# One attention tile added in every turn, maxima ahead of the bias, and an expert's first weights rounded by columns over two turns

## The chip, the cores and the metric

The kernel runs on one core of a Trainium2 chip. The metric is the device time of one execution in microseconds (us). A core has five engines that run side by side and meet only at semaphores: TensorE (PE, matrix products; its weight loads are shown as PEld), VectorE (DVE), ScalarE (ACT), GpSimd (POOL, which here also issues the transfers that gather, scatter and add) and SyncE (SP, which issues plain transfers).

## The reference, cut to what matters

The input is x of 8 x 1024 rows of 256 numbers. Rows are normalised; the result is x plus an attention part plus a mixture-of-experts part.

```python
xn = _layernorm(x)
# attention: 16 heads of 16, causal, a window of 64 keys
q, k, v = heads(xn @ wq + bq), heads(xn @ wk + bk), heads(xn @ wv + bv)
q, k = _rmsnorm(q, qn_w), _rmsnorm(k, kn_w)
scores = where(invalid, -inf, q @ k.T / 4)       # + a constant per row, which a softmax drops
attn_out = softmax(scores) @ v  -> @ wo + bo
# experts: each row goes to its 2 best of 8; the pairs are sorted by expert and cut into 8 equal chunks
topk_vals, topk_idx = top_k(xn @ Wr.T, 2)
h  = gelu(chunks[e] @ W1[e])     # 2048 rows x 256 -> 1024
eo = h @ W2[e]                   # -> 256
ffn_out = zeros.at[row].add(eo * weight)
result = x + attn_out + ffn_out
```

## The kernel before

**Tiles and turns.** The 8192 rows are 64 tiles of 128. After a prologue (normalising, routing, sorting, writing the normalised rows to memory; some 134 us) come 64 turns, written as `turn(...)` once on each engine. Turn i does the attention of tile i and the expert work of unit i, a unit being 256 sorted (row, expert) pairs; the first product with W1 and parts of the attention of unit and tile i + 1 are done ahead in the same turn. An expert has 8 turns (UE = 8), so its weights change every 8 turns. Single precision products are made of three products of rounded halves (high x high, high x low, low x high), so every weight piece is rounded by ACT (`weights_hi`, the high half) and subtracted by DVE (`weights_lo`, the low half).

**Order on PE in a turn** (from `turn` under `@block.tensor`): `scores` (L1170), the q/k projection of the next tile (L1028 into attn_ps), the transposes of the gathered rows (L1114), the 48 products with W2 (`expert_pair`, L1185), `hidden(i + 1, 0)` (L1128, 12 products), the transposes of the exponentials (L1192), `hidden` 1 and 2, the transposes of the inverse sums (L1200), the products with v (L1213), small transposes (L1071, L1120), eight of the twelve products of `hidden` 3, the v projection (`project_v`, L1028 into scores_ps), the last four products of `hidden` 3, the output projection. hidden_ps has two banks, used in turn: `hidden(u, 2)` waits until ACT has taken the result of `hidden(u, 0)` (`gelu`, L556 and L557).

**Order on DVE:** masks merged into the scores (`merge_blocks`, L908), the bias of q and k (`bias_qk`, L754), the maxima (`maxima`, L913), low halves (`split`, L806; `rows_lo`, L795), sums of squares (L758), the root (L770 to L772), the experts' rows times their factors (`expert_rows`, L919), the masked weights (L924), the inverse sums, then `attention_rows` (L947, L950), `keep_k`, `attention_lo`, `values` (L790, L791), `residual` (L960, which gives `acc_done`). Low halves of weights are slotted in: piece 3 in an expert's first turn, pieces 0 and 1 (together) and 2 in the turn before its first. **ACT:** the exponentials (L590, they wait for the maxima), the two functions of `gelu`, copies. In an expert's last turn ACT first rounds pieces 0 and 1 of the next expert, then goes on to the exponentials.

**The output in memory.** It begins as a copy of x (L268). Three kinds of accumulating transfers go to it, all issued by POOL: `add_rows(0)` and `add_rows(1)` (L417), which scatter the experts' rows of the unit, two transfers each, and `add_attention` (L422), which adds finished attention tiles from xn_all. An accumulating transfer reads, adds and writes, so the three kinds are kept apart by waits: `add_rows(0)` of a turn lands before `add_rows(1)` is issued, and that lands before the next turn's `places_second` (L412) and what follows. `add_attention` is called in the first turn of each expert from the second expert on, for the eight tiles of the expert before (1024 KB), in the very last turn for seven tiles (896 KB), and once at the end for one tile (128 KB). In a turn with `add_attention`, POOL puts the gather of the rows two units ahead before `add_rows(0)`, which waits for the attention tiles to land; in the others it follows it. Between these, POOL squares q and k (L376), applies the root (L382) and copies a tile (L372).

**Weights.** SP brings four pieces of 512 KB an expert into the two halves of `raw`. Pieces 0 and 1 are the two row blocks of W1 (`w_piece`, `h1[:, k, :]`), pieces 2 and 3 the two halves of W2. A piece is loaded when the low halves of the piece before it in the same half of `raw` are made.

## Time and profile before

| what | value |
|---|---|
| median of 3 runs | 1426.64 us (1425.39 to 1430.2) |
| profiled execution, its own time | 1425.1 us |
| its span, first to last instruction | 1423.4 us |
| PE busy, instructions | 1320.7 us (93%), 15410 |
| PEld | 1232.8 us (87%) |
| DVE | 1116.5 us (78%) |
| ACT | 1061.4 us (75%) |
| POOL | 854.2 us (60%) |
| mean granted TensorE clock | 0.969 of full speed |
| transfers of finished attention tiles | 7 of 1024 KB (9.8 us to landing), 1 of 896 KB (9.0 us), 1 of 128 KB |
| POOL waiting for the experts' rows to land (places_second, places_first) | 55.7 us in 57 waits, 19.9 us in 8 |

PE has work for 93% of the span, and everything else is to keep it from waiting. The scores products (L1170) open each turn, so their starts are the clock of the kernel: the distance from one to the next is the length of a turn.

### The profile page before, as it was taken

Reading aid. Unit: us, or ns where it says so; the run is one execution under the profiler, and the core shown is the slowest. Engines: PE = TensorE matmul, PEld = TensorE weight load, DVE = VectorE, ACT = ScalarE, POOL = GpSimd, SP = SyncE. Lnnn points to the kernel's source line nnn. Section 1 sums busy time; section 2 is a strip of 40 time slices with the busy share of each in tenths; the row PEclk is TensorE's granted clock in tenths of the full one; section 3 lists DMA queues with packets and bytes.
Section 4 is the critical chain, followed back from the end, with each engine's and each line's share of the span. In section 5 each row is a group of like instructions: output and inputs, shape, how many; then the busy total and the mean of one; then the engine's idle time right before and its main releaser. Section 6 shows DMA issues by size and latency. Waiting matters only on the chain.

```text
span 1423.4 us, 43162 instructions
## 1 busy us (share of the span) xinstructions
PE 1320.7 (93%) x15410; PEld 1232.8 (87%) x15411; DVE 1116.5 (78%) x2172; ACT 1061.4 (75%) x3381; POOL 854.2 (60%) x998
## 2 busy tenths in 40 slices
PE   6746999999999999999999999999999999999994
PEld 6735999998999899988999899998999899998993
DVE  7696877878779777877779777877779777877783
ACT  4644777877778687877778687877778687877782
POOL 6302666666666666666666666666666666666663
PEclk9967999999999999999999999999999999999997
DMA  9653322353225422352225422352224422342224
GB/s 335 213 175 109 72 40 37 68 101 44 40 37 108 61 41 40 64 99 41 41 38 106 63 39 39 66 100 41 41 37 103 67 37 38 67 71 40 42 39 52
DMA packets 81180, 102.86 MB, mean 72 GB/s; under 512 B 7800, under 2 KB 74880, under 8 KB 81024
## 3 DMA queue, kind: packets, MB, share of 16 engines
q0 software_dynamic: 51344, 58.88, 28.8%
q1 hardware_dynamic: 29808, 43.61, 9.4%
q8 instruction: 17, 0.28, 0.1%
q14 instruction: 11, 0.09, 0.0%
HBM read 52.06 MB, written 58.79 MB: 78 GB/s over the span
## 4 chain that ended last, share of the span: by engine, by line
PE 52%; DMA 11%; issue 9%; ACT 9%; DVE 5%; POOL 5%; POOLq 1%; DVEq 0%; ACTq 0%
PE hidden_ps L1128 17%; PE ffn_ps L1185 11%; PE attn_ps L1028 8%; ACT scratch L590 6%; DMA out_dram<-xn_all 6%; PE scores_ps L1170 4%; PE scores_ps L1213 4%; POOL out_dram L417 3%; DMA out_dram<-side,places_first 2%; DMA out_dram<-side,places_second 2%; PE scores_ps L1028 2%; PE scores_ps L1192 2%; DVE nmax L913 2%; PE scores_ps L1200 1%; PE scores_ps L1120 1%
## 5 line engine op out<-in xcount | busy, mean ns | idle before, releaser
L590 ACT ACTIVATE scratch<-scores_ps,nmax 128x64 f32<-128x64 f32 x1024 | 304.7, 328 | 46.9 <-DVE nmax L913 46.9
L1128 PE MATMUL hidden_ps<-gTh,w1h 128*128 128x256 f32 x1024 | 307.7, 301 | 5.9 <-ACT hh L557 3.3
L1128 PE MATMUL hidden_ps<-gTl,w1h 128*128 128x256 f32 x1024 | 291.8, 285 | 0.0
L1185 PE MATMUL ffn_ps<-w2h,hh 128*128 128x256 f32 x1024 | 291.0, 284 | 0.8 <-DVE w2l L800 0.5
L1128 PE MATMUL hidden_ps<-gTh,w1l 128*128 128x256 f32 x1024 | 291.2, 284 | 0.0
L1185 PE MATMUL ffn_ps<-w2l,hh 128*128 128x256 f32 x1024 | 285.2, 278 | 0.0
L1185 PE MATMUL ffn_ps<-w2h,hl 128*128 128x256 f32 x1024 | 284.7, 278 | 0.0
L417 POOL DMA_INDIRECT out_dram<-side,places_second x128 | 225.8, 1764 | 35.8 <-issue 32.8
L417 POOL DMA_INDIRECT out_dram<-side,places_first x128 | 203.7, 1592 | 61.4 <-issue 52.9
L590 ACT ACTIVATION_READ_ACCUMULATOR scratch<-scores_ps,nmax 128x1 f32 x1024 | 226.1, 221 | 0.0
L1128 PEld LDWEIGHTS hidden_ps<-gTh,w1h 128*128 128x128 f32 x1024 | 198.7, 194 | 13.1 <-ACT hh L557 9.3
L556 ACT ACTIVATE hf<-hidden_ps 128x512 f32<-128x512 f32 x256 | 152.9, 597 | 67.4 <-DVE hl L806 53.1
L1128 PEld LDWEIGHTS hidden_ps<-gTl,w1h 128*128 128x128 f32 x1024 | 198.5, 194 | 0.0
L1128 PEld LDWEIGHTS hidden_ps<-gTh,w1l 128*128 128x128 f32 x1024 | 198.1, 193 | 0.0
L1185 PEld LDWEIGHTS ffn_ps<-w2h,hh 128*128 128x128 f32 x1024 | 192.0, 187 | 2.3 <-issue 1.8
L1185 PEld LDWEIGHTS ffn_ps<-w2h,hl 128*128 128x128 f32 x1024 | 192.6, 188 | 0.0
L1185 PEld LDWEIGHTS ffn_ps<-w2l,hh 128*128 128x128 f32 x1024 | 192.2, 188 | 0.0
L382 POOL TENSOR_TENSOR qkb<-qkb,rms 128x512 f32<-128x512 f32 x64 | 67.9, 1061 | 197.2 <-DVE rms L772 197.2
L806 DVE TENSOR_TENSOR hl<-hf,hh 128x512 fp32r<-128x512 f32 x256 | 176.5, 689 | 2.4 <-ACT hh L557 2.4
L398 POOL DMA_INDIRECT xg<-normed_rows,toks x128 | 130.5, 1019 | 79.5 <-POOL toks L393 50.8
L924 DVE TENSOR_TENSOR scratch<-scores_ps,window 128x1024 f32<-128x1024 f32 x128 | 156.6, 1223 | 14.9 <-PE scores_ps L1192 11.7
L557 ACT ACTIVATE hh<-hidden_ps 128x512 fp32r<-128x512 f32 x256 | 152.6, 596 | 0.0
(223 smaller groups left out, 3094.0 us busy)
## 6 DMA issues: line engine op xcount, KB each, us to landing
raw<-in_L_ffn_W_dram SPq DMA_DIRECT2D x32, 512.0 KB, 4.2
normed_rows<-xn_all SPq DMA_DIRECT2D x16, 516.0 KB, 8.8
xn_all<-in_L_attn_x_dram SPq DMA_DIRECT2D x16, 512.0 KB, 8.6
out_dram<-xn_all POOLq DMA_DIRECT2D x7, 1024.0 KB, 9.8
xg<-normed_rows,toks POOLq DMA_INDIRECT x128
out_dram<-side,places_first POOLq DMA_INDIRECT x128
out_dram<-side,places_second POOLq DMA_INDIRECT x128, 3.9
out_dram<-xn_all POOLq DMA_DIRECT2D x1, 896.0 KB, 9.0
```

The lines of the kernel that those rows point to most:

```text
L382: nc.gpsimd.tensor_tensor(q3, q3, rms[:, :].unsqueeze(2).to_broadcast([P, 2 * H, DH]), ALU.mult).then_inc(s["qkn_ready"], 1)
L398: nc.gpsimd.indirect_dma_start(out=xg[:, n, 0:ROW], out_offset=None, in_=xn_rows[:, :], in_offset=bass.IndirectOffsetOnAxis(ap=toks[:, n:n ...
L417: nc.gpsimd.indirect_dma_start(out=out_rows, out_offset=bass.IndirectOffsetOnAxis(ap=places[which][:, n:n + 1], axis=0), in_=yab[:, which, ...
L556: nc.scalar.activation(hf[:, q % 2, :], HB[:, q % 2, :], ACT.Gelu)
L557: nc.scalar.activation(hh[:, 2 * q:2 * q + 2, :], HB[:, q % 2, :].rearrange("p (n r) -> p n r", n=2), ACT.Gelu).then_inc(s["h_evicted"], 1)
L590: ex = nc.scalar.activation(e_sb[:, jj * DC + ag % DC, ag // DC, :], S[:, jj, ag * P:ag * P + WIN], ACT.Exp, bias=nmax[:, u:u + 1], accum_ ...
L806: V.tensor_tensor(hl[:, 2 * q:2 * q + 2, :], hf[:, q % 2, :].rearrange("p (n r) -> p n r", n=2), f32(hh[:, 2 * q:2 * q + 2, :]), ALU.subtr ...
L924: return V.tensor_tensor(pT_sb[:, :, half * NP // 2:(half + 1) * NP // 2, :], S[:, 2 * half, :].rearrange("p (u c) -> p u c", c=P).unsquee ...
L1028: last = MM(dst, a(c), b(c), start=(start and c == 0 and k == 0), stop=(stop and c == n - 1 and k == 2))
L1128: return MM(HB[:, q % 2, (f % 2) * UNIT:(f % 2 + 1) * UNIT], (w1h, w1l, w1h)[k][:, c, f * P:(f + 1) * P], (gTh, gTh, gTl)[k][:, c, :], sta ...
L1170: last = MM(S[:, jj, ag * P:(ag + 1) * P], qz[rows, g, a, :, :].rearrange("p e w -> p (e w)"), kT[rows, g, a * WIN:a * WIN + P], start=not ...
L1185: last = MM(FM[:, n * D:(n + 1) * D], h[:, c, rows], w[:, c, :], start=(n == 0 and c == 0 and k == 0), stop=(n == US - 1 and c == FCH - 1 ...
```

## The change

- `add_attention` takes one tile and is called in every turn but the first, for tile i - 1; the last call, after the last turn, stays. POOL's turn is the same in all turns now: `next_toks(i + 2)` goes ahead of the root and the tile copy, `factors(i + 1)` stands behind `y_evicted`, `add_rows(0)` waits for it, for the factors and for the attention tile's landing, and the gather follows `add_rows(0)`. The semaphore `first_evicted` is gone.
- DVE makes the maxima before it adds the bias of q and k.
- Pieces 0 and 1 of an expert's weights are column halves of W1 (both row blocks, hidden columns 0 to 511 and 512 to 1023) instead of row blocks. Piece 0 is rounded in the last turn but one of the expert before, behind `gelu(i + 1, 1)` on ACT and behind `split(i + 1, 0)` on DVE; piece 1 is rounded at the head of the last turn on ACT, and its low half is made between the sums of squares and the root on DVE. PE waits for piece 0 ahead of `hidden(i + 1, 0)` and for piece 1 ahead of `hidden(i + 1, 2)`.
- The v projection stands behind five of the twelve products of `hidden` 3, where it stood behind eight.

```diff
         def w_piece(e, k):
             if k < 2:
-                return W1v[:, bass.ds(e, 1), k, :]
+                return W1v[:, bass.ds(e, 1), :, k * FF // 2:(k + 1) * FF // 2]
             return W2v[:, bass.ds(e, 1), 4 * (k - 2):4 * (k - 1), :]
         def w_part(h1, h2, k):
             if k < 2:
-                return h1[:, k, :]
-            return h2[:, 4 * (k - 2):4 * (k - 1), :].rearrange("p f d -> p (f d)")
+                return h1[:, :, k * FF // 2:(k + 1) * FF // 2]
+            return h2[:, 4 * (k - 2):4 * (k - 1), :]
+        def raw_part(k):
+            return raw[:, k % 2, :].rearrange("p (c f) -> p c f", c=DC if k < 2 else FCH // 2)
...
-            def add_attention(first_tile, tiles):
-                nc.gpsimd.dma_start(ot[:, bass.ds(first_tile, tiles), :], xn_all[:, bass.ds(first_tile, tiles), 0:D],
+            def add_attention(t):
+                nc.gpsimd.dma_start(ot[:, bass.ds(t, 1), :], xn_all[:, bass.ds(t, 1), 0:D],
                                     accum_op=ALU.add).then_inc(s["attn_added"], 16)
...
-            def turn(i, done=None, first=False, ahead=2):
+            def turn(i, first=False, ahead=2):
                 wait("s_ps", i + 1)
                 nc.gpsimd.tensor_copy(kT[:, :, 0:WIN], kT[:, :, P:P + WIN]).then_inc(s["khalo_ready"], 1)
                 if ahead >= 1:
                     squares(i + 1)
                 if not first:
                     wait("second_added", i * (16 * US))
                 next_places(i, 1, "second_free")
-                if done is not None:
+                if not first:
                     wait("acc_done", i + 1)
-                    add_attention(*done)
+                    add_attention(i - 1)
+                if ahead >= 2:
+                    next_toks(i + 2)
                 if ahead >= 1:
                     rms_norm(i + 1)
                 if ahead >= 2:
                     stage(i + 2)
-                def rows_two_ahead():
-                    wait("y_evicted", i + 2)
-                    if ahead >= 1:
-                        factors(i + 1)
-                    if ahead >= 2:
-                        next_toks(i + 2)
-                        wait("gT_ps", i + 2)
-                        wait("factor_ready", i + 2)
-                        gather(i + 2)
-
-                if done is not None:
-                    first_tile, tiles = done
-                    rows_two_ahead()
-                    wait("attn_added", 16 * NE if ahead == 0 else first_tile * (16 // UE) + 16)
+                wait("y_evicted", i + 2)
+                if ahead >= 1:
+                    factors(i + 1)
+                if not first:
+                    wait("attn_added", i * 16)
                 wait("first_free", i + 1)
-                wait("first_evicted", i + 1)
                 add_rows(0, "first_added")
-                if done is None:
-                    rows_two_ahead()
+                if ahead >= 2:
+                    wait("gT_ps", i + 2)
+                    wait("factor_ready", i + 2)
+                    gather(i + 2)
                 wait("first_added", (i + 1) * (16 * US))
...
@@ act turn; left is 1 in the last turn but one of an expert, 0 in the last @@
-                if last:
-                    weights_hi(e + 1, 0)
+                if left == 0:
                     weights_hi(e + 1, 1)
...
                     gelu(i + 1, 1)
-                if last:
+                if left == 1:
+                    weights_hi(e + 1, 0)
+                if left == 0:
                     act.wait_ge(s["y_ps"], i + 1)
                     weights_hi(e + 1, 2)
...
@@ dve turn @@
                 merge_blocks(i)
+                maxima(i)
                 if ahead >= 1:
                     bias_qk(i + 1)
-                maxima(i)
...
                 split(i, 3)
-                if last:
-                    weights_lo(e + 1, 0)
-                    weights_lo(e + 1, 1)
                 if ahead >= 1:
                     rows_lo(i + 1)
                     square_sums(i + 1)
                     half_squares(i + 1)
+                if left == 0:
+                    weights_lo(e + 1, 1)
+                if ahead >= 1:
                     refine_root(i + 1)
...
                     split(i + 1, 0)
-                if last:
+                if left == 1:
+                    weights_lo(e + 1, 0)
+                if left == 0:
                     weights_lo(e + 1, 2)
...
@@ pe turn; V_AT = 5 @@
                 if last_turn:
-                    pe.wait_ge(s["w_split"], (e + 1) * PIECES + 2)
+                    pe.wait_ge(s["w_split"], (e + 1) * PIECES + 1)
...
                     hidden(i + 1, 1)
+                if last_turn:
+                    pe.wait_ge(s["w_split"], (e + 1) * PIECES + 2)
+                if ahead >= 1:
                     hidden(i + 1, 2)
...
-                    hidden(i + 1, 3, 0, HIDDEN * 2 // 3)
+                    hidden(i + 1, 3, 0, V_AT)
                     pe.wait_ge(s["at_ready"], i + 1)
                     project_v(i + 1)
-                    hidden(i + 1, 3, HIDDEN * 2 // 3, HIDDEN)
+                    hidden(i + 1, 3, V_AT, HIDDEN)
```

## Rows read from the trace of the kernel before

**Rows 1.** Timeline of PE: scores products that open turns (start us, us, instruction).

```profile
154.62 1.17 PE L1170 MATMUL scores_ps<-kT,qz 32*128 32x128 f32 x32
...
710.44 1.17 PE L1170 MATMUL scores_ps<-kT,qz 32*128 32x128 f32 x32
...
749.10 1.17 PE L1170 MATMUL scores_ps<-kT,qz 32*128 32x128 f32 x31
...
769.78 1.17 PE L1170 MATMUL scores_ps<-kT,qz 32*128 32x128 f32 x32
...
789.24 1.17 PE L1170 MATMUL scores_ps<-kT,qz 32*128 32x128 f32 x32
...
813.44 1.17 PE L1170 MATMUL scores_ps<-kT,qz 32*128 32x128 f32 x32
...
832.75 1.17 PE L1170 MATMUL scores_ps<-kT,qz 32*128 32x128 f32 x32
...
1390.66 1.17 PE L1170 MATMUL scores_ps<-kT,qz 32*128 32x128 f32 x32
```

**Rows 2.** Chain that ended last, 770 to 800 us (start us, us, what).

```profile
776.71 10.96 DMA out_dram<-xn_all
```

**Rows 3.** Page, transfers (instruction, count, KB each, median us to landing).

```profile
out_dram<-side,places_second POOLq DMA_INDIRECT x128, 3.9
out_dram<-xn_all POOLq DMA_DIRECT2D x1, 128.0 KB, 3.1
```

**Rows 4.** Timeline of POOL: the root's product, and the last turn's first add.

```profile
719.91 1.06 POOL L382 TENSOR_TENSOR qkb<-qkb,rms 128x512 f32<-128x512 f32 x1 [3.67 <-DVE rms L772]
...
1405.66 1.67 POOL L417 DMA_INDIRECT out_dram<-side,places_first  x1 [8.18 <-DMA out_dram<-xn_all]
```

**Rows 5.** Timeline of PEld, turn from 710.44: weight loads and idle before them.

```profile
718.88 0.19 PEld L1128 LDWEIGHTS hidden_ps<-gTh,w1h 128*128 128x128 f32 x1
...
722.93 0.19 PEld L1128 LDWEIGHTS hidden_ps<-gTh,w1h 128*128 128x128 f32 x1 [0.28 <-ACT hh L557]
...
726.65 0.19 PEld L1128 LDWEIGHTS hidden_ps<-gTh,w1h 128*128 128x128 f32 x1
...
727.57 0.19 PEld L1028 LDWEIGHTS scores_ps<-wqkvh,xTh 128*128 128x128 f32 x1
...
729.73 0.18 PEld L1170 LDWEIGHTS scores_ps<-kT,qz 32*128 32x128 f32 x1 [0.22 <-issue]
```

**Rows 6.** Timeline of ACT, same turn: the first exponential.

```profile
715.16 0.32 ACT L590 ACTIVATE scratch<-scores_ps,nmax 128x64 f32<-128x64 f32 x1 [0.82 <-DVE nmax L913]
```

**Rows 7.** Timeline of PEld, turns from 769.78 and 813.44: hidden loads.

```profile
778.67 0.19 PEld L1128 LDWEIGHTS hidden_ps<-gTh,w1h 128*128 128x128 f32 x1
...
786.08 0.19 PEld L1128 LDWEIGHTS hidden_ps<-gTh,w1h 128*128 128x128 f32 x1
...
822.08 0.19 PEld L1128 LDWEIGHTS hidden_ps<-gTh,w1h 128*128 128x128 f32 x1
```

**Rows 8.** Timeline of DVE, turn from 710.44.

```profile
713.31 0.69 DVE L754 TENSOR_TENSOR qkb<-attn_ps,qkv_bias 128x512 f32<-128x512 f32 x1
713.91 1.21 DVE L913 TENSOR_REDUCE nmax<-scores_ps 128x16 f32<-128x1024 f32 x1
...
726.17 0.69 DVE L947 TENSOR_TENSOR lT<-scores_ps,lT 128x512 f32<-128x512 f32 x1 [1.16 <-PE scores_ps L1213]
726.89 0.42 DVE L950 TENSOR_TENSOR at<-lT 128x256 f32<-128x256 f32 x1
...
729.09 0.42 DVE L791 TENSOR_TENSOR v<-scores_ps,qkv_bias 128x256 f32<-128x256 f32 x1
```

**Rows 9.** Timelines of ACT and DVE, turn from 749.10: one weight piece.

```profile
763.17 1.08 ACT L498 ACTIVATE w2h<-raw 128x1024 fp32r<-128x1024 f32 x1
...
764.28 1.24 DVE L800 TENSOR_TENSOR w2l<-raw,w2h 128x1024 fp32r<-128x1024 f32 x1
```

More of the change, by code:

```diff
@@ L550, in weights_hi @@
                 act.wait_ge(raw_loaded[k % 2], (e * 2 + k // 2 + 1) * 16)
-                copy(w_part(w1h, w2h, k), raw[:, k % 2, :]).then_inc(s["w_hi"], 1)
+                copy(w_part(w1h, w2h, k), raw_part(k)).then_inc(s["w_hi"], 1)
             def gelu(u, q):
@@ L609, in attention_hi, with turn @@
                 copy(aTh[:, :, :].rearrange("p c t -> p (c t)"), at[:, :]).then_inc(s["aTh_ready"], 1)
-            def turn(e, i, last, ahead=2):
-                if last:
-                    weights_hi(e + 1, 0)
+            def turn(e, i, left, ahead=2):
+                if left == 0:
                     weights_hi(e + 1, 1)
@@ L639, in _ @@
             with act.Fori(0, NE - 1) as e:
-                with act.Fori(0, UE - 1) as j:
-                    turn(e, e * UE + j, False)
-                turn(e, e * UE + (UE - 1), True)
+                with act.Fori(0, UE - 2) as j:
+                    turn(e, e * UE + j, None)
+                turn(e, e * UE + (UE - 2), 1)
+                turn(e, e * UE + (UE - 1), 0)
             with act.Fori(NT - UE, NT - 2) as i:
-                turn(NE - 1, i, False)
-            turn(NE - 1, NT - 2, False, ahead=1)
-            turn(NE - 1, NT - 1, False, ahead=0)
+                turn(NE - 1, i, None)
+            turn(NE - 1, NT - 2, None, ahead=1)
+            turn(NE - 1, NT - 1, None, ahead=0)
         @block.vector
@@ L961, in residual, with turn @@
                                 ALU.add).then_inc(s["acc_done"], 1)
-            def turn(e, i, first, last, ahead=2):
+            def turn(e, i, first, left, ahead=2):
                 steps[0] = 0
                 merge_blocks(i)
+                maxima(i)
                 if ahead >= 1:
                     bias_qk(i + 1)
-                maxima(i)
                 if first:
@@ L986, in turn @@
                     split(i + 1, 0)
-                if last:
+                if left == 1:
+                    weights_lo(e + 1, 0)
+                if left == 0:
                     weights_lo(e + 1, 2)
@@ L1001, in turn, with mixed @@
                 assert ahead < 2 or steps[0] == PER
-            def mixed(e, i, first, last):
+            def mixed(e, i, first, left):
                 cur[0] = i * PER + base
-                turn(e, i, first, last)
+                turn(e, i, first, left)
             with dve.Fori(0, NE - 1) as e:
-                mixed(e, e * UE, True, False)
-                with dve.Fori(1, UE - 1) as j:
-                    mixed(e, e * UE + j, False, False)
-                mixed(e, e * UE + (UE - 1), False, True)
-            mixed(NE - 1, NT - UE, True, False)
+                mixed(e, e * UE, True, None)
+                with dve.Fori(1, UE - 2) as j:
+                    mixed(e, e * UE + j, False, None)
+                mixed(e, e * UE + (UE - 2), False, 1)
+                mixed(e, e * UE + (UE - 1), False, 0)
+            mixed(NE - 1, NT - UE, True, None)
             with dve.Fori(NT - UE + 1, NT - 2) as i:
-                mixed(NE - 1, i, False, False)
+                mixed(NE - 1, i, False, None)
             cur[0] = base + PER * (NT - 2)
-            turn(NE - 1, NT - 2, False, False, ahead=1)
+            turn(NE - 1, NT - 2, False, None, ahead=1)
             cur[0] += steps[0]
-            turn(NE - 1, NT - 1, False, False, ahead=0)
+            turn(NE - 1, NT - 1, False, None, ahead=0)
         @block.tensor
```

30 lines of the change are left out of this document (12 added, 18 removed).

## The prediction, as written before the changed kernel ran

> **What bounds the kernel now.** Read the shares first: PE has work for 93% of the span and no other engine for more than 78%, so a microsecond is gained only where PE waits. Where that is, the starts of the turns tell [rows 1]. A plain turn takes 832.75 - 813.44 = 19.31 us. An expert's first turn (769.78 to 789.24) takes 19.46, its second (789.24 to 813.44) 24.20, its last (749.10 to 769.78) 20.68. From the second turn's start to the last one's there are 1390.66 - 154.62 = 1236.0 us for 62 turns; 62 x 19.31 are 1197.2, so 38.8 us are lost in special turns. Seven last turns take 7 x 1.37 = 9.6 of them, seven first ones 7 x 0.15 = 1.1; the remaining 28.1 belong to the second turns of the seven later experts, 4.0 each.
>
> What stands behind the 4.0 is on the chain of waits: the eight attention tiles take 10.96 us to land [rows 2], add_rows(0) of that turn waits for it, add_rows(1) for that, and the next turn finds POOL still issuing while PE needs q and k squared. In the last turn the same wait is 8.18 us of idle POOL [rows 4], and there only POOL's work is left.
>
> The plain turn has a wait too. The load for the third quarter of the hidden product (722.93) stood idle for ACT's function of the first quarter [rows 5]; ACT had begun its exponentials 0.82 us late because the maxima were not there [rows 6], and the maxima stood behind the bias [rows 8]. How much PE loses by it shows against a first turn, which has no such stall: from the first load of hidden to the first of its last quarter it takes 786.08 - 778.67 = 7.41 us [rows 7], in the plain turn 726.65 - 718.88 = 7.77 [rows 5]: 0.36 more.
>
> **The change part by part.**
>
> Attention tiles. The seven waits of the second turns go: -28.1. In the last turn seven tiles (9.0 us to land, the table) become one, 3.1 [rows 3]: -5.9, as add_rows(0), add_rows(1) and the final add follow one another there; DVE's rows are ready ahead of that.
>
> What is added is a transfer of 3.1 us in 55 more turns, with the issue on POOL (0.9 or so by its share of the tail, an estimate) and the waits around it. On POOL it stands ahead of the root's product, which had 3.67 us of idle time before it [rows 4]; squares start later by the maxima (1.2 us), and about 1.5 us stay free. Behind it are queued next_toks, the root's product and the tile copy, for which PE waits only some 6 us later. add_rows(0) now waits for both halves of the experts' rows (before: the first), 0.65 us more, but the factors and the order word are out of its way afterwards, so the gather comes no later. The landing is covered by the root and the copy. Is the chain of additions itself short enough for a turn? Two kinds of rows at an issue of 1.67 [rows 4] and 3.9 to land [rows 3] make 11.1, the tile 3.1, and some six steps of about 0.5 between them (an estimate): 17 to 18 us against 19.3. So the cost is zero, with 1 to 2 us of cover; every microsecond beyond the cover would come in all 63 turns.
>
> The Trainium skill speaks against this edit ("DMA: Bandwidth & Descriptors", Rules for kernel authors: coalesce many small transfers into one large one, each paying a fixed cost). The trace agrees on the fixed part, as an eighth of the bytes still takes 3.1 of 9.8 us; what it would do to the time is the first rival below.
>
> Maxima ahead of the bias. The starts are 713.91 and 713.31 [rows 8], so the maxima come 0.60 us earlier, perhaps 0.1 more as the merge comes earlier. The exponentials follow up to the 0.82 us they waited [rows 6], the function of the first quarter with them, and the stall at 722.93 goes: up to -0.36. What is late next is DVE's masked weights and PE's own order. The gain is not 0.36 in each turn, however: in the turn from 813.44 the hidden product began at 822.08, 8.64 us in [rows 7], in the one from 710.44 at 718.88, 8.44 in [rows 1, 5], and yet 832.75 came after the same 19.31 us: the stall took up the 0.20. There only 0.16 is to be had. I take 0.24 between the two. The bias is 1.2 us later; POOL's squares and the sums of squares have that much room before the root.
>
> The v projection earlier. Its first load is at 727.57 [rows 5], with three products less ahead of it (0.35) at 727.22. It needs DVE's result, which ends at 726.89 + 0.42 = 727.31 [rows 8]: PE waits some 0.14 us where it didn't. For this v is ready about 0.21 us earlier (before: 729.09 + 0.42 = 729.51 [rows 8]), and the scores of the next turn start at 729.73 after 0.22 idle [rows 5], just behind it. So -0.15 to +0.14 in a turn; I take +0.02.
>
> A plain turn is then 0.22 us shorter. There are 41 of this kind (five an expert and one more at the end, the second turns among them): -9.0. The upper bound is 41 x 0.45 = -18, the lower +6. First turns get nothing: they had no stall to lose.
>
> Weights by columns. A piece costs ACT 1.08 and DVE 1.24 [rows 9]. In the last turn ACT does one piece ahead of the exponentials, not two, and DVE one piece, not two, ahead of the experts' rows, in time it used to wait. What PE saw of them was 20.68 - 19.31 = 1.37, of which 0.53 are the four opening products of an expert (they fall before the turn's mark) and stay. In both of the last turns there is now one piece just before attention_rows on DVE, which had 1.16 us idle there [rows 8]; the piece takes 1.24, starts only when ACT has made its copy after its second function, and attention_rows itself should be 0.24 earlier. It ends some 0.45 late (0.1 to 0.8), and the v projection, now closer behind it, passes that on. Last turns: from +1.37 to +0.53 + 0.45 over a plain turn, and that 0.22 shorter: -0.6 each, -4.3. Turns before the last: +0.45 - 0.22 = +0.23, +1.6. Together -2.7, bounds -9 and +5. The transfers of column halves land long before they are needed, in a turn's time.
>
> The sum: 28.1 + 5.9 + 9.0 + 2.7 = 45.7 us. The profiled execution took 1425.1 us (span 1423.4 and 1.7 around it), so 1379.4; the median of the runs was 1.5 us above it, so the median should be 1381.
>
> **The rivals.**
>
> The tile's landing comes to lie on the path of every turn (the page's rule). The mechanism is the chain of additions: if each landing takes 1.1 us more than its median, as the eight tiles' did (10.96 [rows 2] against 9.8), the chain has three such landings in a turn, 17.5 + 3.3 = 20.8 us, 1.5 over a turn: 63 x 1.5 = +95, less the 34 of the stalls and the tail, 1486. It decides from 19.3 us of chain on, and the kernel is slower than before from 19.9 on. For it: nothing else in the kernel orders so many landings. Against it: places_second waited under 1 us a time before, and the new landing falls into idle time.
>
> The stalls go and nothing more: PE's plain turn stays 19.31, since the v projection now waits for attention_rows, or masked weights take the stall's place. Then 9.0 + the 1.5 of the weight turns are missing: about 1391. For it: several semaphores come within 0.1 us of PE's need. Against it: the 7.41 us of the first turn.
>
> The stall turns keep half of their cost, because POOL is late for another reason (squares behind the bias, the chain of additions catching up only slowly after an expert's last turn): 1381 + 14 = 1395 to 1400.
>
> More than forecast: the whole 0.36 in every plain turn and the v projection a gain of 0.1: 41 x 0.24 more, 1370.
>
> **How the numbers follow.** A measurement of this kernel can tell 0.3%, some 4 us, from no change. Chances: the forecast 0.52, only the stalls 0.20, more than forecast 0.12, half of the stalls 0.09, the chain of additions on the path 0.07, of which 0.01 falls around no change. Faster 0.92, within 0.3% 0.02, slower 0.06. The range of 8 in 10 goes from 1366 (below the good case) to 1399 (over the case without a shorter turn and most of the halved stalls).
>
> **What the profile after would show.** Second turns of 19.1 us like their neighbours; no idle POOL before add_rows(0) of the last turn; exponentials 0.6 to 0.8 us earlier after the scores; no idle weight load at the third quarter of hidden; 18.95 to 19.2 for a plain turn; attention_rows late in the two last turns of an expert. It would be wrong if places_second or add_rows(0) waited for a landing for more than a microsecond in each turn, or if the load of the v projection stood idle by more than 0.2 us.

## The result and the profile after

The changed kernel takes 1407.56 us (median of 4 runs, 1406.33 to 1408.44), the kernel before 1427.6 us on the same chip: a ratio of 0.9859, with a 95% interval of 0.9844 to 0.9874. The forecast was 1381 us with 1366 to 1399 for the range. The direction is right. The gain is 20 us where 46 were expected, and the time lies outside the range.

The page after: span, busy time and share of each engine, the chain by engine, and the transfer of one attention tile.

```profile
span 1405.2 us, 43385 instructions
PE 1317.3 (94%) x15410; PEld 1229.7 (88%) x15411; DVE 1141.9 (81%) x2172; ACT 1060.3 (75%) x3381; POOL 911.7 (65%) x1053
...
PE 75%; DVE 10%; issue 4%; DMA 2%; POOL 0%; DVEq 0%; ACT 0%; POOLq 0%
...
out_dram<-xn_all POOLq DMA_DIRECT2D x64, 128.0 KB, 3.1
```

The profiled execution took 1406.78 us itself. PE's busy time fell by only 3.4 us, so nearly all of the gain is waiting that PE no longer does; transfers are 2% of the chain that ended last, 11% before. The 64 tile adds land in 3.1 us, as forecast.

The starts of turns, PE timeline (start us, us, instruction); they answer to [rows 1].

```profile
138.66 0.39 PE L1167 MATMUL scores_ps<-kT,qz 32*128 32x128 f32 x4
...
690.04 0.39 PE L1167 MATMUL scores_ps<-kT,qz 32*128 32x128 f32 x4
709.66 0.39 PE L1167 MATMUL scores_ps<-kT,qz 32*128 32x128 f32 x4
...
748.59 0.39 PE L1167 MATMUL scores_ps<-kT,qz 32*128 32x128 f32 x4
768.52 0.39 PE L1167 MATMUL scores_ps<-kT,qz 32*128 32x128 f32 x4
788.78 0.39 PE L1167 MATMUL scores_ps<-kT,qz 32*128 32x128 f32 x3
808.23 0.39 PE L1167 MATMUL scores_ps<-kT,qz 32*128 32x128 f32 x4
...
1377.21 0.39 PE L1167 MATMUL scores_ps<-kT,qz 32*128 32x128 f32 x4
```

The second turn of the expert (788.78 to 808.23) takes 19.45 us where [rows 1] had 24.20; the stall is gone. The last turn of an expert (748.59 to 768.52) takes 19.93 instead of 20.68. But a plain turn (690.04 to 709.66) takes 19.62 instead of 19.31, and should have taken 19.09. All starts, sorted by kind of turn (means, after less before, and what the forecast had), account for the 18.2 us between the two spans:

| part | before, us | after, us | change in all | forecast |
|---|---|---|---|---|
| start of turn 0 | 134.1 | 138.7 | +4.6 | 0 |
| turn 0 | 20.52 | 21.32 | +0.8 | 0 |
| first turns of experts, 7 | 19.44 | 20.03 | +4.1 | 0 |
| second turns, 7 | 23.45 | 19.53 | -27.5 | -29.6 |
| other plain turns, 34 | 19.29 | 19.53 | +8.1 | -7.5 |
| turns before the last of an expert, 7 | 19.31 | 19.50 | +1.3 | +1.6 |
| last turns, 7 | 20.64 | 19.95 | -4.8 | -4.3 |
| from the start of turn 63 | 32.8 | 27.9 | -4.8 | -5.9 |

The start of turn 0 is mostly scatter between executions: over the traces of this study it lies at 134.1 to 138.7 us, and at 137.2 in a kernel whose prologue is that of the kernel before. What failed is the plain turn, and less so the first one.

What PE waits for, from the list of waits (us in total, times, longest us):

```profile
PEld scores_ps L1024 <- DVE at L943: 24.2, 58, 0.5
...
PEld ffn_ps L1182 <- DVE hl L799: 5.2, 8, 0.9
```

The first line was not there before, where no wait of PE for the attention rows was counted. In 58 turns the load of the v projection now stands idle for the attention rows, by some 0.4 us each. The timeline of the turn from 690.04, in order of time over all engines:

```profile
692.66 1.22 DVE L906 TENSOR_REDUCE nmax<-scores_ps 128x16 f32<-128x1024 f32 x1
...
693.80 0.68 DVE L747 TENSOR_TENSOR qkb<-attn_ps,qkv_bias 128x512 f32<-128x512 f32 x1
693.91 0.31 ACT L581 ACTIVATE scratch<-scores_ps,nmax 128x64 f32<-128x64 f32 x1
...
704.47 1.15 PE L1210 MATMUL scores_ps<-scratch,v 64*32 64x128 f32 x64
...
705.36 1.02 POOL L402 DMA_INDIRECT xg<-normed_rows,toks  x1 [0.30 <-issue]
...
706.05 0.69 DVE L940 TENSOR_TENSOR lT<-scores_ps,lT 128x512 f32<-128x512 f32 x1 [1.13 <-PE scores_ps L1210]
...
706.62 0.19 PEld L1125 LDWEIGHTS hidden_ps<-gTh,w1l 128*128 128x128 f32 x1
...
706.78 0.43 DVE L943 TENSOR_TENSOR at<-lT 128x256 f32<-128x256 f32 x1
...
707.26 0.19 PEld L1024 LDWEIGHTS scores_ps<-wqkvh,xTh 128*128 128x128 f32 x1 [0.45 <-DVE at L943]
```

Follow the products with v: they end at 704.47 + 1.15 = 705.62. VectorE's first instruction of the attention rows (L940) needs beside them only ACT's copy of the inverse sums, which ended at 705.09, and starts at 706.05, 0.43 us behind. I call this distance the lag. Before, it was 0.06 in every plain turn. The rows end at 707.21, 17.17 into the turn, where [rows 8] had them at 16.87. The load behind them starts at 707.26 with 0.45 of idle time. The one thing that is new at this spot is on POOL: the gather was issued at 705.36, 15.32 into the turn and 0.26 ahead of the end of the products; before it came 15.7 to 16.4 into a plain turn, behind that end. The maxima start 692.66 - 690.04 = 2.62 into the turn instead of 3.47 [rows 1, 8], 0.85 earlier where the forecast had 0.60 to 0.70.

The same trace has turns of the other kind. In five of the seven first turns of experts the gather came 0.28 to 0.75 us behind the end of the products, and there the copy followed them by 0.04 to 0.06. The turn from 454.43:

```profile
469.48 1.28 PE L1210 MATMUL scores_ps<-scratch,v 64*32 64x128 f32 x64
...
470.79 0.69 DVE L940 TENSOR_TENSOR lT<-scores_ps,lT 128x512 f32<-128x512 f32 x1 [1.03 <-PE scores_ps L1210]
...
471.49 1.02 POOL L402 DMA_INDIRECT xg<-normed_rows,toks  x1 [0.30 <-issue]
```

### The profile page after: what moved, and what is told of

Its sections match the earlier page's. It is cut to its first block, busy times and chain, and to the rows that moved or that the text cites. A ratio compares the mean times of both kernels' runs of the same rounds, so it can differ in the third digit from the quotient of the medians.

```text
span 1405.2 us, 43385 instructions
## 1 busy us (share of the span) xinstructions
PE 1317.3 (94%) x15410; PEld 1229.7 (88%) x15411; DVE 1141.9 (81%) x2172; ACT 1060.3 (75%) x3381; POOL 911.7 (65%) x1053
## 4 chain that ended last, share of the span: by engine, by line
PE 75%; DVE 10%; issue 4%; DMA 2%; POOL 0%; DVEq 0%; ACT 0%; POOLq 0%
PE ffn_ps L1182 23%; PE hidden_ps L1125 20%; PE attn_ps L1024 9%; PE scores_ps L1210 5%; PE scores_ps L1167 5%; PE scores_ps L1024 4%; PE scores_ps L1189 3%; DVE lT L940 3%; PE hidden_ps L1110 2%; DVE at L943 2%; PE scores_ps L1197 1%; DVE hl L799 1%; DVE scratch L917 1%; DVE w2l L793 1%; DVE scores_ps L901 1%
## 5 line engine op out<-in xcount | busy, mean ns | idle before, releaser
L1125 PE MATMUL hidden_ps<-gTh,w1h 128*128 128x256 f32 x1024 | 299.5, 292 | 1.5 <-issue 1.5
L1125 PE MATMUL hidden_ps<-gTl,w1h 128*128 128x256 f32 x1024 | 288.8, 282 | 0.0
L421 POOL DMA_INDIRECT out_dram<-side,places_first x128 | 208.8, 1631 | 73.6 <-issue 64.1
L421 POOL DMA_INDIRECT out_dram<-side,places_second x128 | 209.0, 1633 | 44.7 <-issue 41.0
L1125 PEld LDWEIGHTS hidden_ps<-gTh,w1h 128*128 128x128 f32 x1024 | 194.4, 190 | 1.8 <-issue 1.8
L1125 PEld LDWEIGHTS hidden_ps<-gTh,w1l 128*128 128x128 f32 x1024 | 194.1, 190 | 0.0
L799 DVE TENSOR_TENSOR hl<-hf,hh 128x512 fp32r<-128x512 f32 x256 | 181.6, 709 | 2.9 <-ACT hh L548 2.9
L380 POOL TENSOR_TENSOR sq<-qkb 128x512 f32<-128x512 f32 x64 | 94.5, 1476 | 115.0 <-DVE qkb L747 112.9
L402 POOL DMA_INDIRECT xg<-normed_rows,toks x128 | 137.1, 1071 | 39.5 <-issue 37.5
```

Source lines behind the costliest of these rows:

```text
L380: nc.gpsimd.tensor_tensor(sq, qkb[:, :], qkb[:, :], ALU.mult).then_inc(s["sq_ready"], 1)
L402: nc.gpsimd.indirect_dma_start(out=xg[:, n, 0:ROW], out_offset=None, in_=xn_rows[:, :], in_offset=bass.IndirectOffsetOnAxis(ap=toks[:, n:n ...
L421: nc.gpsimd.indirect_dma_start(out=out_rows, out_offset=bass.IndirectOffsetOnAxis(ap=places[which][:, n:n + 1], axis=0), in_=yab[:, which, ...
L799: V.tensor_tensor(hl[:, 2 * q:2 * q + 2, :], hf[:, q % 2, :].rearrange("p (n r) -> p n r", n=2), f32(hh[:, 2 * q:2 * q + 2, :]), ALU.subtr ...
L1125: return MM(HB[:, q % 2, (f % 2) * UNIT:(f % 2 + 1) * UNIT], (w1h, w1l, w1h)[k][:, c, f * P:(f + 1) * P], (gTh, gTh, gTl)[k][:, c, :], sta ...
```

## The experiments

"Lag" is always the distance from the end of the last product with v to the start of the first attention copy, as the median over the turns; "plain turn" is the mean of 32 (the third to sixth of each expert). Ratios are against the kernel before on the same chip.

| version | median, us | ratio, 95% interval | plain turn | lag |
|---|---|---|---|---|
| kernel before | 1425.2 to 1428.5 | 1 | 19.30 | 0.06 |
| changed kernel | 1407.56 | 0.9859, 0.9844 to 0.9874 | 19.54 | 0.43 |
| gather_late | 1411.94 | 0.9904, 0.988 to 0.9927 | 19.57 | 0.04 |
| v_at_8 | 1392.63 | 0.9767, 0.9746 to 0.9789 | 19.34 | 0.43 |
| late_v8 | 1422.15 | 0.9967, 0.9949 to 0.9985 | 19.77 | 0.04 |
| before_max | 1416.48 | 0.9924, 0.9902 to 0.9945 | 19.09 | 0.06 |
| pool_order_v8 | 1385.83 | 0.9714, 0.9694 to 0.9735 | 19.16 | 0.06 |
| toks_back_v8 | 1392.01 | 0.9763, 0.9737 to 0.9789 | 19.27 | 0.06 |
| b_tiles | 1397.02 | 0.9787, 0.9767 to 0.9807 | 19.29 | 0.22 |
| b_v5 | 1424.51 | 0.998, 0.9965 to 0.9995 | 19.28 | 0.06 |
| pool_order_v5 | 1387.99 | 0.9706, 0.969 to 0.9723 | 19.17 | 0.06 |
| max_early_gather | 1424.65 | 0.9977, 0.9963 to 0.9991 | 19.21 | 0.27 |
| rows_pool_order | 1395.85 | 0.9765, 0.9749 to 0.9782 | 19.12 | 0.06 |
| first_bias | 1385.41 | 0.969, 0.9673 to 0.9706 | 19.18 | 0.06 |
| behind_pv | 1387.34 | 0.9731, 0.97 to 0.9762 | 19.18 | 0.06 |
| behind_pv_v8 | 1389.14 | 0.9732, 0.9703 to 0.9761 | 19.25 | 0.05 |

### First look: the gather and the v projection

gather_late is the changed kernel with one wait of POOL, until the attention rows are done:

```diff
                     wait("factor_ready", i + 2)
+                    wait("at_ready", i + 1)
                     gather(i + 2)
```

> The changed kernel with one wait more on POOL: the two gathers of a turn are issued only when attention_rows is done (at_ready). Theory A, the issue of the first gather (15.3 us into a turn) holds DVE's attention_rows back by 0.37 us in every plain turn and PE waits for that at the v projection: the lag from the last product with v to attention_rows falls from 0.43 to 0.06 us, the idle time before the v projection's load goes away, a plain turn goes from 19.4 to 19.6 down to 19.05 to 19.25, the time from 1407.6 to about 1388. Theory B, the lag comes from elsewhere (PE's own products end later than the records say): lag and time stay, 1405 to 1410. Theory C, the gather now comes 1.5 us later and something behind it is late (the rows for PE's transposes, the places of the next add): slower than 1408.

The lag went to 0.04, and yet the time went up. The first gather came 18.1 us into the turn, so the whole chain of additions moved back: in 59 turns POOL now waited for the attention tile's landing (85.9 us in all), and the weight loads of PE's transposes of the gathered rows started 2.87 us into the turn instead of 2.38. This removes one delay and makes another.

v_at_8 moves only the v projection back:

```diff
-            V_AT = 5
+            V_AT = 8
```

> The changed kernel with the v projection behind eight products of the last hidden quarter again. Theory A: PE waits 0.5 us for attention_rows in each turn because only five products stand ahead; with eight it waits 0.15 to 0.2, and v is ready at the same time as now, so that the next turn's scores, which then wait for v, start some 0.25 us earlier: 56 turns, about 14 us, 1393. Rival: the earlier v projection is what starts the next turn early, and without it the turn is as long or longer: 1407 to 1415.

15 us less. The lag was as before, but three more hidden products covered most of it. The timeline of its turn from 214.02:

```profile
230.59 0.42 DVE L943 TENSOR_TENSOR at<-lT 128x256 f32<-128x256 f32 x1
...
230.77 0.19 PEld L1125 LDWEIGHTS hidden_ps<-gTh,w1l 128*128 128x128 f32 x1
...
231.07 0.19 PEld L1024 LDWEIGHTS scores_ps<-wqkvh,xTh 128*128 128x128 f32 x1
```

The attention rows end at 230.59 + 0.42 = 231.01; the loads follow each other by 0.12, and this one by 0.30. So 0.18 us of the delay still reached PE.

late_v8 is both edits together.

> Both edits: gathers behind at_ready, v projection behind eight products. Theory A: no load of the v projection waits; the scores of the next turn wait for v by 0.1 us or so as in the kernel before; about the same as the late gather alone, 1385 to 1392. If the two gains add up instead (20 and 14 us): 1373.

A plain miss, 1422.15 us. Moving the projection back gained 15 us in v_at_8 and costs 10 here: the plain turn is 19.77 us, against 19.57 in gather_late. PE's transposes of the gathered rows now wait for these rows to land in nearly every turn, where gather_late had 9.9 us of it in 10 waits:

```profile
PE hidden_ps L1111 <- DMA xg<-normed_rows,toks: 26.6, 58, 7.4
```

So a gather behind the attention rows is too late by itself. Why the place of the projection adds to it isn't shown.

before_max is the kernel before with `maxima(i)` ahead of `bias_qk(i + 1)` and nothing else.

> The kernel before with one edit: maxima ahead of the bias. If the stall at the third hidden quarter is all that counts, a plain turn goes from 19.31 to 19.0 to 19.15 and the time from 1427 to about 1416. If, as theory A says, POOL's chain comes forward with the maxima too and its first gather (15.74 us into the turn, just behind the start of attention_rows) now starts ahead of attention_rows, that one lags by 0.3 to 0.4 us and the gain is gone: 1424 to 1430. The seven long turns with eight attention tiles stay at 22 to 24 us.

Plain turns of 18.99 and 19.19 us, as the forecast's step had them (19.31 - 0.22), and a lag of 0.06. So this step holds. What it did not foresee: first turns went from 19.44 to 19.81, last turns from 20.64 to 21.42.

### Which part of the changed kernel makes the lag

pool_order_v8 has V_AT = 8 and POOL's queue in the order of the kernel before, with a tile add in every turn:

```diff
-                if ahead >= 2:
-                    next_toks(i + 2)
                 if ahead >= 1:
                     rms_norm(i + 1)
                 if ahead >= 2:
                     stage(i + 2)
-                wait("y_evicted", i + 2)
-                if ahead >= 1:
-                    factors(i + 1)
                 if not first:
                     wait("attn_added", i * 16)
                 wait("first_free", i + 1)
+                wait("first_evicted", i + 1)
                 add_rows(0, "first_added")
+                wait("y_evicted", i + 2)
+                if ahead >= 1:
+                    factors(i + 1)
                 if ahead >= 2:
+                    next_toks(i + 2)
                     wait("gT_ps", i + 2)
```

> The changed kernel with the V projection back behind load 8 and GpSimd's queue in the order of the kernel before: the first half's adds released by the first half alone, then the factors, then the list of tokens, then the gather. A tile add stays in every turn. Theory A (the gather, issued 0.25 us ahead of the end of the last product with v, holds VectorE's first attention copy back by 0.37 us, and that delay reaches TensorE): the gather now starts 0.5 us or more later than 15.3 us into the turn, the copy starts 0.04 to 0.06 us after the last product with v, plain turns take 19.0 and 19.2 us instead of 19.2 and 19.4, and the time is 1380 to 1385 us. Theory B (the added 128 KB transfer and GpSimd's own length set the turn, not the place of the gather): as with the projection alone moved back, 1390 to 1395 us.

1385.83 us, just above theory A's 1380 to 1385, and a plain turn of 19.16 us. The timeline of its turn from 213.52:

```profile
227.91 1.16 PE L1210 MATMUL scores_ps<-scratch,v 64*32 64x128 f32 x64
...
229.13 0.69 DVE L940 TENSOR_TENSOR lT<-scores_ps,lT 128x512 f32<-128x512 f32 x1 [0.93 <-PE scores_ps L1210]
...
229.25 1.04 POOL L402 DMA_INDIRECT xg<-normed_rows,toks  x1 [0.89 <-POOL toks L397]
```

The products end at 229.07, the copy starts at 229.13, and the gather comes behind it at 229.25.

toks_back_v8 has V_AT = 8 and moves only `next_toks(i + 2)`, to directly ahead of the gather.

> The changed kernel with the V projection back behind load 8 and only the copy of the token list moved back, from ahead of the root's product to directly ahead of the gather; everything else of the new order stays. Theory A: the gather starts 0.5 to 0.6 us later, behind the start of the first attention copy, whose lag falls from 0.43 to 0.06 us; 1380 to 1386 us. Theory B: no difference from the 1392.6 us measured with the projection alone moved back, or slower by the copy's 0.5 us where the chain of additions is full.

Half a miss: the lag fell to 0.06 as expected, the time stayed at 1392.0 us. The first copy of the inverse sums (L930 in the changed kernel), which takes 0.28 us in the kernel before and 0.52 in the changed one, took 0.60 here beside the issue of an expert's add, and the products with v then came 0.1 us later than in v_at_8. Why the sum of such small shifts ate all of the gain is not settled.

b_tiles is the kernel before with only the tile adds and POOL's new order; b_v5 the kernel before with only V_AT = 5.

> The kernel before with only the one-tile adds and GpSimd's new order. If the stalls go and nothing else comes (28.1 + 5.9 us as in the forecast), 1392 us. Theory A: the gather is issued 0.3 to 0.4 us earlier than in the kernel before, and meets the first attention copy if it comes ahead of it: a lag of 0.3 to 0.45 us then shows in every plain turn, of which at V projection behind load 8 about 0.2 reaches TensorE: 1400 to 1404 us.

1397.0 us, a gain of 30.2: 4 us short of the 34.0 that the stalls and the tail were to give, and better than theory A expected. The lag was 0.22 us, with the gather issued 0.04 us ahead of the end of the products with v instead of 0.26; but with the maxima still behind the bias it cost a plain turn nothing (19.29 us). In this trace the first turns and the prologue are longer, the plain ones are not.

> The kernel before with only the V projection behind load 5 instead of 8 of the fourth hidden quarter. The forecast's term: +0.02 us a turn or less, 1427 to 1429 us. Theory A (TensorE then waits for the attention rows in every turn, which behind load 8 were just in time): the wait is 0.2 to 0.35 us in each of 64 turns, 1440 to 1448 us.

Theory A missed here: 1424.5 us, no slower than before, if anything 3 us faster. Load 5 costs nothing as long as the attention rows are on time.

### The two edits together, and the price of the others

pool_order_v5 is pool_order_v8 with V_AT = 5.

> As with GpSimd's old order and a tile add a turn, but with the V projection behind load 5, as in the changed kernel: the two edits of the changed kernel that differ, apart. Theory A (the V projection behind load 5 costs only because the attention rows come 0.25 to 0.4 us late; by themselves they end at 16.76 us, and the projection's natural place is 16.66 us): TensorE waits 0.15 us for them, which the later loads give back; no difference from the 1385.8 us with load 8, 1384 to 1389 us. Rival (load 5 is too early in any order once the maxima are ahead): 0.2 us in every turn, 1398 us or more.

1388.0 us. With and without the lag and with V_AT at 5 and 8 there are now four times: 1407.6 and 1392.6 with it, 1388.0 and 1385.8 without. The lag costs 7 us behind load 8 and 20 behind load 5; load 5 costs 15 us with it and 2 without, which the scatter of the runs does not tell from nothing. (The four were measured on different chips; by the ratios the lag costs 8 and 22 us, and load 5 costs 13 with it and nothing without.)

max_early_gather is before_max with the token list and the factors made ahead of `add_rows(0)` and the gather directly behind it; no transfer is added, and the seven-tile adds stay.

> The kernel before with the maxima ahead of the bias, as measured at 1416.5 us, and besides only GpSimd's order changed: token list and factors made ahead of the first half's adds, the gather issued directly behind them. The seven-tile adds stay, no transfer is added. Theory A: the gather starts at about 15.1 us instead of 15.7, the first attention copy then starts 0.35 to 0.45 us behind the last product with v instead of 0.06, plain turns take 19.2 and 19.4 instead of 19.0 and 19.2, and the 55 turns without a stall give 1424 to 1428 us. Rival (it was the added transfer): no change, 1416 us.

1424.65 us against 1416.5: the new order alone costs 8 us, without any added transfer. The lag is back, at 0.2 to 0.3 us, less than expected, and so is the plain turn's length, 19.21 against 19.09. (Its profiled execution was 4 us below its median, so the turn shows less than the runs.)

rows_pool_order is pool_order_v8 with pieces 0 and 1 as row blocks again, all rounded in the last turn, as in the kernel before.

> The version at 1385.8 us (GpSimd's old order, tile add every turn, V projection behind load 8, maxima ahead) with the first weights of the experts back in rows and all in the last turn. By the forecast's own term for the columns, 2.7 us more: 1388.5 us. By the last turns of the kernel before with the maxima ahead (21.45 us, against 19.6 to 19.9 us with columns), 1.6 us in each of seven turns, less some tenths in the turns before them: 1395 to 1398 us.

1395.85 us, the second number. The column halves are worth 10 us here (7 by the ratios), not 2.7. A last turn of it on PE (the PE timeline, 21.45 us from start to start):

```profile
583.58 0.39 PE L1157 MATMUL scores_ps<-kT,qz 32*128 32x128 f32 x4
...
605.03 0.39 PE L1157 MATMUL scores_ps<-kT,qz 32*128 32x128 f32 x4
```

first_bias is pool_order_v8 with one more edit on DVE:

```diff
                 merge_blocks(i)
+                if first:
+                    bias_qk(i + 1)
                 maxima(i)
-                if ahead >= 1:
+                if ahead >= 1 and not first:
                     bias_qk(i + 1)
```

> The version at 1385.8 us with one edit: in an expert's first turn the bias is again ahead of the maxima. In the first turns of every version with the maxima ahead, VectorE's split of the last hidden quarter takes 1.53 us instead of 0.68 us, beside GpSimd's squares, which the later bias has moved onto it (1.94 us instead of 1.03 us), and TensorE waits 0.40 us for it. Theory: these turns fall from 19.9 to 19.5 us, eight of them: 1382 to 1383 us. If it is the weights' own subtraction, which stands in that turn alone, and not the squares: no change, 1386 us.

The first turns that it was made for are told from these rows. The timeline of a first turn of the changed kernel (from 611.73), from the bias to the split:

```profile
615.59 0.68 DVE L747 TENSOR_TENSOR qkb<-attn_ps,qkv_bias 128x512 f32<-128x512 f32 x1
...
616.19 1.21 DVE L793 TENSOR_TENSOR w2l<-raw,w2h 128x1024 fp32r<-128x1024 f32 x1
...
616.36 1.94 POOL L380 TENSOR_TENSOR sq<-qkb 128x512 f32<-128x512 f32 x1 [2.02 <-DVE qkb L747]
...
617.32 1.53 DVE L799 TENSOR_TENSOR hl<-hf,hh 128x512 fp32r<-128x512 f32 x1
```

and of first_bias (from 601.29):

```profile
604.88 1.04 POOL L380 TENSOR_TENSOR sq<-qkb 128x512 f32<-128x512 f32 x1 [0.80 <-DVE qkb L747]
...
605.84 1.21 DVE L793 TENSOR_TENSOR w2l<-raw,w2h 128x1024 fp32r<-128x1024 f32 x1
...
606.97 0.69 DVE L799 TENSOR_TENSOR hl<-hf,hh 128x512 fp32r<-128x512 f32 x1
```

The theory of the collision holds: away from the squares the split takes 0.69 us again and the squares 1.04, and the waits of PE for this split (5.2 us in the changed kernel) are gone from the list. Four of the seven first turns fell to 19.3 to 19.5 us. The time did not follow, 1385.4 us: second turns went from 19.19 to 19.49 us, and single first turns (32 and 56) were 21.06 and 20.32. What was saved in one turn was mostly given back in the next; by what isn't settled. One trace of it is that POOL's add_rows(0) waited for the attention tile's landing in 43 turns (69.0 us in all), against 17 (26.3 us) in pool_order_v8.

### The moment of the gather by itself

What was open was whether the moment at which the gather is issued is enough, since the old order differs in three things at once. behind_pv is the changed kernel, V_AT = 5, with this:

```diff
                     wait("factor_ready", i + 2)
+                    wait("pv_ps", i + 1)
                     gather(i + 2)
```

> The changed kernel (V projection behind load 5) with one wait added: GpSimd issues the gather only when the last product with v is done, 15.6 us into the turn, instead of 15.1 to 15.3 us. No instruction is moved in any queue. Theory A (the gather's issue, when it comes shortly ahead of VectorE's first attention copy, holds that copy back, and this alone makes the changed kernel slower than its parts): the lag of the copy falls from 0.43 to 0.06 us, TensorE's wait at the V projection from 0.5 to 0.15 us, and the time comes to that of the version with GpSimd's old order, 1386 to 1391 us. Rival (the factors or the token list, which stand ahead of the first half's adds in this order, do it): 1400 us or more.

1387.34 us: one wait in POOL's queue takes 20 us from the changed kernel (18 by the ratios), at the same granted clock of 0.974 in both traces. The timeline of its turn from 212.75:

```profile
227.16 1.15 PE L1211 MATMUL scores_ps<-scratch,v 64*32 64x128 f32 x64
...
228.36 0.69 DVE L941 TENSOR_TENSOR lT<-scores_ps,lT 128x512 f32<-128x512 f32 x1 [0.75 <-PE scores_ps L1211]
...
229.08 0.42 DVE L944 TENSOR_TENSOR at<-lT 128x256 f32<-128x256 f32 x1
...
229.30 0.19 PEld L1126 LDWEIGHTS hidden_ps<-gTh,w1l 128*128 128x128 f32 x1
229.34 1.07 POOL L402 DMA_INDIRECT xg<-normed_rows,toks  x1 [1.60 <-issue]
...
229.56 0.19 PEld L1025 LDWEIGHTS scores_ps<-wqkvh,xTh 128*128 128x128 f32 x1
```

and from its list of waits the line that answers to the 24.2 us above:

```profile
PEld scores_ps L1025 <- DVE at L944: 5.3, 15, 0.4
```

The products end at 228.31, the copy starts at 228.36. The attention rows end at 229.50, 16.75 into the turn, and the v projection's load follows its predecessor by 0.26 us, so it waits some 0.14 us, which is the forecast's number. The copy of the inverse sums takes 0.53 us in this version as it did in the changed kernel (0.52), so its slowing is no part of the 20 us. The gather itself is issued 0.9 us later in the turn than in pool_order_v8, and that is still early enough.

behind_pv_v8 is the same with V_AT = 8.

> The same wait in the version with the V projection behind load 8 (1392.6 us without the wait). Theory A: 1384 to 1389 us, plain turns of 19.0 and 19.2 us. Rival: no change, 1392 us, or slower, as the gather issued behind the attention rows altogether was (1422.2 us).

1389.14 us, just above the 1384 to 1389 of theory A. The plain turn is 19.25, not 19.0 or 19.2. Here, too, load 5 and load 8 can't be told apart.

The best versions, pool_order_v8, pool_order_v5, first_bias, behind_pv and behind_pv_v8, lie at ratios of 0.969 to 0.973 with intervals that overlap or touch. Each beats both kernels, by some 3% and by 1.3 to 1.7%; behind_pv does it with the smallest edit.

## Why the prediction was wrong

- **The seven stalls, -28.1.** Right: second turns are 19.53 us, and b_tiles keeps 30.2 of the 34.0 us of this term and the tail together.
- **The tail, -5.9.** Nearly: -4.8. add_rows(0) of the last turn still waits, where the prediction expected no idle POOL; it is for one tile now, 3.10 us where [rows 4] had 8.18; add_rows(1) and the last tile follow it one by one, as the step said:

```profile
1387.81 1.63 POOL L421 DMA_INDIRECT out_dram<-side,places_first  x1 [3.10 <-DMA out_dram<-xn_all]
...
1394.46 1.54 POOL L421 DMA_INDIRECT out_dram<-side,places_second  x1 [3.17 <-DMA out_dram<-side,places_first]
...
1400.62 0.92 POOL L426 DMA_DIRECT2D out_dram<-xn_all  x1 [2.77 <-DMA out_dram<-side,places_second]
```

- **The added tile adds and POOL's new order, 0. This is the step that failed.** The transfer itself costs a plain turn nothing (b_tiles 19.29 us, 19.30 before). But the step wrote of the factors and the order word that they "are out of its way afterwards, so the gather comes no later", and took that as an answer. It comes earlier, 15.1 to 15.3 us into the turn instead of 15.7 to 16.4, ahead of VectorE's first attention copy, which then starts 0.37 us late. It measured +20 us (changed kernel less pool_order_v5, or less behind_pv). The new order is not enough by itself: with it alone the gather is 0.04 ahead of the end of the products (b_tiles) and costs a plain turn nothing; with the maxima moved too it is 0.26 ahead, and PE has less slack at the v projection. The prediction looked at what each queue waits for, and not at what runs beside what.
- **Maxima ahead of the bias.** Right in a plain turn, as before_max shows: -0.21 with the v projection as before, and in plain turns no wait of a load for ACT at the third quarter of hidden. The first exponential starts at 693.91, 3.87 into the turn, against 4.72 in [rows 1, 6]. Incomplete elsewhere: "First turns get nothing" was +0.4 us in each, because the later bias puts POOL's squares beside DVE's split. The 1.2 us of room before the root were there; the room beside the split was not.
- **The v projection, +0.02.** Right by itself: b_v5 is within 3 us of before, and in behind_pv the wait is the forecast 0.14. In the changed kernel it was 0.5 in place of 0.14, since DVE's rows were late for the reason above. This is also where the prediction's own test ("if the load of the v projection stood idle by more than 0.2 us") struck, with 0.45.
- **Weights by columns, -2.7.** The differences between the traces are about right (last turns -4.8, the turns before them +1.3; without the lag, in pool_order_v5, -4.9 and +0.8). The step's mechanism is there as well: in the two last turns of each expert the attention copy starts 0.31 to 0.36 us behind the products even in behind_pv, as VectorE is still at the weight piece, some 0.3 late where the forecast had 0.45; in rows_pool_order no turn has this. As an edit beside the others it was mis-sized: it is worth 7 to 10 us (rows_pool_order less pool_order_v8), since with the maxima ahead the row version's last turn grows from 20.64 to 21.42 us.
- **The rivals.** The chain of additions did not come onto the path: the tile lands in 3.1 us, and POOL waited for such a landing only 6 times, 9.5 us in all, the last turn's 3.1 among them. "Only the stalls go" (1391 us) named the place at which it went wrong, PE's v projection waiting for the attention rows, and let it take back only what the maxima gave. It took more. Only the chain of additions had the plain turn longer than before, for another reason.

Without the lag the kernel is at 1386 to 1388 us. The 5 to 7 us that are left to the forecast's 1381 lie in the first turns (7 x 0.5), in the other plain turns (34 x 0.1, 19.17 where the forecast had 19.08), in turn 0 (0.4), in the tail (1 to 1.5) and in the scatter of the prologue; in the traces these make some 8 us, as the median before lay 1.5 above its trace. They hold no single cause.

## What to carry to other kernels

A queue entry that gets out of its way earlier is not free: what it then runs beside has to be looked up as well, for the engines whose instructions start there; here these were the issues of GpSimd's transfers and its two-input instructions, beside VectorE's. Where several engines meet within 0.1 us of PE's need, an edit that takes away slack (V_AT here, 2 us alone) and one that adds a small delay (the lag, 7 us alone) cost 20 to 22 us together, so they have to be timed together. A wait that puts an unhurried transfer behind an instruction on the path can be worth more than the idle time it makes.

## What the runs showed of the hardware

- **The issue of an indirect transfer on GpSimd, a few tenths of a microsecond ahead, held back the start of a VectorE instruction that reads PSUM.** A gather issued 0.26 us ahead of the end of the products made the copy start 0.43 us behind them; issued 0.41 ahead (max_early_gather), 0.31; 0.04 ahead (b_tiles), 0.22; issued behind the copy's start, 0.06. In the first two the copy starts 0.69 and 0.72 us after the gather, in the third 0.26, so it is no fixed time after the issue. A gather issued 1.05 to 1.13 ahead, in six second turns of the kernel before, held nothing back: 0.04. The issue of an expert's add did the same as a gather's. In first_bias (turn from 290.34) it stands 0.24 ahead of the end at 305.98, and the copy starts 0.43 behind that end:

```profile
304.82 1.16 PE L1212 MATMUL scores_ps<-scratch,v 64*32 64x128 f32 x64
...
305.74 1.56 POOL L421 DMA_INDIRECT out_dram<-side,places_first  x1 [0.30 <-issue]
...
306.41 0.69 DVE L940 TENSOR_TENSOR lT<-scores_ps,lT 128x512 f32<-128x512 f32 x1 [1.41 <-PE scores_ps L1212]
```

  The copy's own duration stayed 0.69 us. By the Trainium skill ("SBUF — State Buffer", Who interferes with whom) a VectorE instruction with at most one input in SBUF, outside the two-port modes, does not contend with GpSimd. This copy has one input in PSUM and one in SBUF and no such mode is seen in its duration; the trace differs from the rule in when the copy starts. behind_pv shows that the moment of the issue decides; by which path is open.
- **Two-input instructions of VectorE and GpSimd held each other up.** In the first turn above the low half of the weights ran from 616.19 to 617.40, the squares on GpSimd, ready at 616.36, ended at 618.30, and the split, begun at 617.32, ended at 618.85. Squares of 1.04 us begun at 617.40 would end at 618.44, and the split of 0.69 behind them at 619.1: within 0.3 us this is one after the other, not side by side. The same section of the Trainium skill has it so: a VectorE instruction with two inputs in SBUF contends with a GpSimd one that reads SBUF, and the later of them waits. Beside the maxima, whose input is in PSUM, the squares took 1.04 us (first_bias, above) and nothing was lengthened, which agrees too.
- **The same edit differs by what it runs beside.** The maxima took 0.2 us from each plain turn and added 0.4 to each first and 0.8 to each last one, with no change in the work done.
